# Graph layer on one core: source indices first, gather indices copied ahead, shared sums copied by ScalarE

## The chip, the cores and the metric

The kernel runs on one core of a Trainium2 chip. The metric is the device time of one execution in microseconds (us), lower is better. TensorE appears as PE, VectorE as DVE, ScalarE as ACT, GpSimd as POOL, and the queue that issues most transfers as SP.

## What is computed

The input x has 6,250 nodes of 256 features. There are 106,250 edges, given by two integer arrays `src` and `dst`, sorted by `dst`, with two numbers of weight per edge, of which the first is used.

```
h    = relu(layernorm(x))
e    = concat(h[src], h[dst]) @ W1 + b1
deg  = segment_sum(1, dst);  w = eig[:, 0];  s = segment_sum(|w|, dst) + 1e-8
mean = segment_sum(e, dst) / max(deg, 1)
av   = segment_sum(e * |w / s[dst]|, dst)
dx   = |segment_sum(e * (w / s[dst]), dst) - h|
out  = (concat(h, mean, av, dx) @ W2 + b2) * snorm
out  = relu(batchnorm(out, gamma, beta))
result = x + h + out
```

## The kernel before

The edges are cut into tiles of 128, four tiles to a group, 208 groups (g0 to g207), and six groups to a period (index `k`; the last period has four). For each tile POOL issues one indirect transfer that gathers 128 rows of h by source index. PE multiplies each group's gathered rows by a small selection matrix (L527, semaphore `passed`), ACT copies the product to `grp` (L705), PE turns it (L538, L539), and DVE adds it into the running sums `acc` (L910). While the groups of period k run, the six parts of block k-1 of 182 nodes are worked off: PE applies W1 and W2 (L545, L552), and DVE normalizes and combines (L922 to L926).

`acc` has two halves of 9 planes of 396 columns. The last 214 columns of a block's half are the first 214 of the next one's. In part 1 of each block, DVE first waits until all sums of the block are added, finishes the block before it, copies those shared sums to the other half (L957, `acc_shifted`), and then forms the inverses (L960 to L962). SP waits for `acc_shifted` before it loads further first sums into `acc`; DVE waits for it before the third group's addition of the period.

POOL's stream of gathers, in order: the first ten groups ("early", L411) gather rows of x itself, normalized afterwards by DVE and ACT (L983 to L996, L693). From g10 on POOL gathers rows of h from a buffer in HBM (L451) into a ring of three groups. Group g10 waits for the index copy of period 1, g12 for that of period 2 (`idx_ready`), and g13 and all later ones wait until the group three before has been summed by PE. The index copy of period k+1 (`stage`, L888) is made by DVE in the third group of period k.

Before the loop there is a prologue. SP loads src, dst and then x in 13 parts. POOL casts src, dst and the weights to float (L403 to L406), after a wait for both src and dst (`edges_loaded`). PE turns them (L470), and ACT copies them out (`take_edges`, L669) at the fifth of its 13 steps over x, source indices first. The first gather waits for the copies of the source indices. PE spreads the first dst of each run to all partitions (L475), which DVE needs in `take_records` (L764) at its fifth step. Meanwhile DVE and ACT normalize x: each of the 13 steps is statistics (L793, L806), root (L652), reciprocal (L799), shift (L813), and four activations (L659). After the last step DVE clears 1,926 columns of `acc` (L833) and starts on the early groups.

The change makes ACT wait for this in its part 1:

```
act.wait_ge(added, (j + 1) * (RUNS * GROUPS))
act.wait_ge(out_done, j)
act.activation(acc[:, 1 - b, :, 0:AHEAD], acc[:, b, :, NB:W], ACT.Copy).then_inc(acc_shifted, 1)
```

Of the kernel before, what the change touches and what calls it, by code (L numbers as in the profile page):

```python
# [9 lines left out]
ACT = mybir.ActivationFunctionType  # L10
AX_X = mybir.AxisListType.X

P = 128
# [3 lines left out]
RUNS = 2  # L17
RUN_TILES = 2
# [5 lines left out]
GROUPS = 6  # L24
# [6 lines left out]
REL, DST, ABS_W, W_ = 0, 1, 2, 3  # L31
# [4 lines left out]
def build(nc, x, src, dst, eig, snorm, W1, b1, W2, b2, gamma, beta, out):  # L36
# [31 lines left out]
    with ctx:  # L68
# [3 lines left out]
        def sem(name):  # L72
            return ctx.enter_context(nc.semaphore(name))
# [93 lines left out]
        small_loaded = sem("small_loaded")  # L167
        w_loaded = sem("w_loaded")
        edges_cleared = sem("edges_cleared")
        edges_loaded = sem("edges_loaded")  # L170
        eig_loaded = sem("eig_loaded")
        consts = sem("consts")
        edges_float = sem("edges_float")
# [70 lines left out]
        def super_of(s):  # L244
            return (SUPER, P) if s < supers else (1, tail_rows)
# [8 lines left out]
        def known(number, *values):  # L254
            return isinstance(number, int) and number in values
# [37 lines left out]

        @block.sync
        def _(sp):
            def load_edges(a, to):
                sp.dma_start(to[:, 0:full_rb, :], a[0:full_rb * P * P].rearrange("(r t e) -> t r e", r=full_rb, t=P)
                             ).then_inc(edges_loaded, 16)

            def load_edges_rest(a, to):  # L300
                sp.dma_start(to[0:rest_rows, full_rb, :],
                             a[full_rb * P * P:(full_rb * P + rest_rows) * P].rearrange("(t e) -> t e", e=P)
                             ).then_inc(edges_loaded, 16)
                sp.dma_start(to[rest_rows:rest_rows + 1, full_rb, 0:tail_edges],
                             a[(full_rb * P + rest_rows) * P:E].rearrange("(t e) -> t e", t=1)).then_inc(edges_loaded, 16)

            load_edges(src, raw_i[0])
            load_edges(dst, raw_i[1])
            sp.wait_ge(edges_cleared, 3)
            load_edges_rest(src, raw_i[0])  # L310
            load_edges_rest(dst, raw_i[1])
            for s in range(supers + 1):
                n, rows = super_of(s)
                sp.dma_start(xh[0:rows, super_chunks(s), :], super_rows(x, s)).then_inc(x_loaded[s], 16)
            sp.wait_ge(acc_zeroed, 1)
# [67 lines left out]
        def _(pool):  # L383
# [15 lines left out]
            pool.iota(seg_gen[:, :], [[1, segs]], base=1, channel_multiplier=0).then_inc(thresholds, 1)  # L399
            pool.memset(ring[:, :, D], 1.0).then_inc(ring_ones, 1)  # L400
            pool.memset(early_a[:, :, D], 1.0).then_inc(early_ones, 1)
            pool.wait_ge(edges_loaded, 16 * 6)
            pool.tensor_copy(raw_f[0], raw_i[0]).then_inc(edges_float, 1)  # L403
            pool.tensor_copy(raw_f[1], raw_i[1]).then_inc(edges_float, 1)
            pool.wait_ge(eig_loaded, 16 * 3)
            pool.tensor_copy(raw_f[2], eig_sb[:, :, :].rearrange("p r (e k) -> p r e k", k=2)[:, :, :, 0]  # L406
                             ).then_inc(edges_float, 1)

            def gather_early(g):
                for t in range(g * TILES, (g + 1) * TILES):  # L410
# [5 lines left out]
            pool.wait_ge(edges_copied, -(-rows_in // 4))  # L416
            for g in range(2 * RING):
                gather_early(g)
            pool.wait_ge(flag_ready, 1)
            pool.wait_ge(bases_set, 1)  # L420
            pool.memset(early_b[:, :, D], 1.0).then_inc(early_ones, 1)
# [38 lines left out]
        def _(pe):  # L460
            pe.wait_ge(consts, 5)
            fill = 0
            for a in range(3):
                pe.wait_ge(edges_float, a + 1)
                for first in range(0, rows_in, 4):
                    if fill >= 4:
                        pe.wait_ge(edges_copied, fill - 3)
                    for r in range(first, min(first + 4, rows_in)):
# [2 lines left out]
                                            raw_f[a][0:rows, r, :], ident[0:rows, 0:rows])  # L471
                    last.then_inc(edges_turned, 1)
                    fill += 1
            pe.wait_ge(edges_copied, fill)
            pe.matmul(bank[6][:, 0:all_runs], ones[0:1, :], edges_f[0:1, DST, 0:slots:RUN_TILES], start=True, stop=True  # L475
                      ).then_inc(base_spread, 1)
            pe.wait_ge(voted, 1)
            pe.matmul(bank[7][:, 0:1], ones[:, :], vote, start=True, stop=True).then_inc(vote_sum, 1)

# [154 lines left out]
        def _(act):  # L634
# [25 lines left out]
                                          scale=rstd[0:rows, c:c + 1])  # L660
                last.then_inc(h_ready, 1)

            def take_edges():
                fill = 0
                for to in (edges_src, edges_f[:, DST, :], edges_f[:, W_, :]):
                    for first in range(0, rows_in, 4):
                        m = min(4 * P, slots - first * P)
                        act.wait_ge(edges_turned, fill + 1)
                        act.activation(to[:, first * P:first * P + m], bank[fill % 4][:, 0:m], ACT.Copy  # L669
                                       ).then_inc(edges_copied, 1)  # L670
                        fill += 1
                act.wait_ge(edges_copied, fill)
                act.activation(edges_f[:, ABS_W, :], edges_f[:, W_, :], ACT.Abs).then_inc(edges_copied, 1)

            for s in range(supers + 1):
                root(s)
                if s == 4:
                    take_edges()
                if s:
                    normal(s - 1)  # L680
            normal(supers)
# [25 lines left out]
            def part(p, j, b):  # L707
                start, off, w = block_of(j)
                if p == 0:
                    act.wait_ge(h_turned, j + 1)  # L710
                    if not known(j, 0):
                        act.wait_ge(diff_ready, j)
                        act.wait_ge(h_used, j)
                    act.activation(h_blk[:, :, 0:w], feat_ps[:, :, 0:w], ACT.Copy).then_inc(h_copied, 1)  # L714
                if p == 1:
                    act.wait_ge(b_done, j + 1)
                    for h in range(HALVES):
                        last = act.activation(b_rows[:, h, 0:w], feat_ps[:, h, 0:w], ACT.Identity, bias=b1_t[:, h:h + 1])  # L718
# [23 lines left out]
        def _(dve):  # L742
# [6 lines left out]

            rel = edges_f[:, REL, :]  # L750
            dve.memset(acc[:, 0, :, 0:NB], 0.0).then_inc(acc_zeroed, 1)
            dve.memset(seg_at[:, :], 0).then_inc(prep, 1)
            chained[0] += 1
            for u in (0, 1):
# [61 lines left out]
            for s in range(supers + 1):  # L816
                statistics(s)
                if s:
                    inverse(s - 1)
                variance(s)  # L820
                if s:
                    offset(s - 1)
                if s == 0:
                    set_consts()
                if s == 4:
                    take_records()
                if s == 6:
                    cast_votes()
                if s == 8:
                    set_flag()  # L830
            inverse(supers)
            offset(supers)
            dve.memset(acc[:, 0, :, NB:W], 0.0).then_inc(acc_zeroed, 1)  # L833

            dve.wait_ge(edges_copied, 3 * (-(-rows_in // 4)) + 1)
            with dve.If(fast(dve) == 0):
# [107 lines left out]
            def part(p, j, b):  # L944
                start, off, w = block_of(j)
                to = [acc[:, b, v * PARTS:v * PARTS + HALVES, off:off + w] for v in range(SUMS)]
                deg, weight_abs, weight = [acc[:, b, v * PARTS + HALVES, off:off + w] for v in range(SUMS)]
                inv_deg, inv_abs = inv[:, 0, 0:w], inv[:, 1, 0:w]
                if p == 1:
                    if known(j, periods):  # L950
                        dve.wait_ge(added, all_runs)
                    else:
                        dve.wait_ge(added, (j + 1) * (RUNS * GROUPS))
                    if not known(j, 0):
                        finish(j - 1, 1 - b)
                    if not known(j, periods):
                        dve.tensor_copy(acc[:, 1 - b, :, 0:AHEAD], acc[:, b, :, NB:W]).then_inc(acc_shifted, 1)  # L957
                    if not known(j, 0):
                        dve.wait_ge(diff_ready, j)
                    dve.tensor_single_scalar(inv_deg, deg, 1.0, ALU.max)  # L960
                    step(j, 1, dve.tensor_single_scalar(inv_abs, weight_abs, SUM_EPS, ALU.add))
                    dve.reciprocal(inv[:, :, 0:w], inv[:, :, 0:w]).then_inc(rows_ready, 1)  # L962
                if p == 2:
                    dve.wait_ge(rows_ready, j + 1)
                    dve.wait_ge(b_ready, j + 1)
                    value(0, deg, inv_deg, j, 2, to[0], w).then_inc(val_ready, 1)
                if p == 3:
# [36 lines left out]
            def group(k, b, q):  # L1004
# [19 lines left out]
                        add(k * GROUPS + m, m, b)  # L1024
                else:
                    select(k, q + 1)
                if q == 2 and not known(k, periods):
                    stage(k + 1, 1 - b, rest * TILES if known(k, periods - 1) else per_period)
                if known(k, 1, 2):
                    for s in residual_at[k][q]:  # L1030
                        add_residual(s)

            dve.wait_ge(small_loaded, 64)
            early_statistics(0)
            early_statistics(1)
# [54 lines left out]
```

## Time and profile before

| | before |
|---|---|
| time, median of 3 runs | 1164.62 us (1163.49 to 1165.87) |
| time of the profiled execution | 1163.57 us |
| its span | 1161.4 us |
| busy share: PE, DVE, ACT, POOL | 69%, 59%, 18%, 70% |
| mean granted TensorE clock | 0.903 of full speed |

The span is the time from the first to the last instruction of the profiled execution; some 2.2 us of its time lie outside. A busy share is an average over the whole span. It does not say which engine sets the end; for that one reads what each engine waited for.

### The profile page before, as it was taken

How to read it: one execution, taken by the hardware profiler on the slowest of the kernel's cores; microseconds unless marked ns; L12 is line 12 of the kernel's file. 1: busy time of each engine (PE TensorE's matmuls, PEld its weight loads, DVE VectorE, ACT ScalarE, POOL GpSimd, SP SyncE). 2: the span in 40 equal slices, each digit the busy share in tenths (PEclk: the TensorE clock that was granted, in tenths of full speed). 3: DMA queues.
4: the chain of work that ended last, by engine and by line, in shares of the span. 5: the costliest groups of instructions: out<-in, count | busy, mean ns of one | idle time of the engine just before them, and what ended most of it. 6: DMA issues, size and time to landing. Idle time of an engine off the chain costs nothing.

```text
span 1161.4 us, 17923 instructions
## 1 busy us (share of the span) xinstructions
PE 806.1 (69%) x4997; PEld 622.8 (54%) x4997; DVE 682.8 (59%) x1783; ACT 207.5 (18%) x495; POOL 817.7 (70%) x853
## 2 busy tenths in 40 slices
PE   2047777877777777776777678677777777777774
PEld 1025555655555555555555566555555555555564
DVE  3878755555555555565555555555555555555565
ACT  4673011111111111111111111111111111111116
POOL 2774777777777777777777777777777777777700
PEclk9998899888888889999999988988888888899997
DMA  9963444444444454444444444445544444444306
GB/s 291 339 205 95 129 140 142 141 141 141 142 138 142 142 142 139 141 142 140 129 129 136 141 136 142 141 141 143 141 142 141 141 141 142 140 140 141 107 12 221
DMA packets 117123, 170.81 MB, mean 147 GB/s; under 512 B 16779, under 2 KB 90477, under 8 KB 117101
## 3 DMA queue, kind: packets, MB, share of 16 engines
q0 software_dynamic: 39936, 109.11, 32.1%
q1 hardware_dynamic: 75227, 60.58, 17.8%
q10 hardware_dynamic: 1938, 0.85, 0.3%
q8 instruction: 10, 0.16, 0.1%
q14 instruction: 12, 0.10, 0.0%
HBM read 156.84 MB, written 13.64 MB: 147 GB/s over the span
## 4 chain that ended last, share of the span: by engine, by line
POOL 28%; issue 23%; PE 18%; DMA 16%; DVE 7%; ACT 4%; DVEq 2%; SPq 0%; POOLq 0%; ACTq 0%
POOL ring L451 28%; DMA ring<-h_rows,idx 16%; PE bank L527 8%; PE bank L545 5%; PE bank L552 2%; DVEq L1013 2%; PE bank L538 2%; ACT y_t L737 1%; ACT y_t L659 1%; DVE acc L910 1%; PE bank L539 1%; DVE spread_b L925 1%; DVE stats L983 1%; DMA xh<-in_x 1%; ACT ring L693 1%
## 5 line engine op out<-in xcount | busy, mean ns | idle before, releaser
L451 POOL DMA_INDIRECT ring<-h_rows,idx x792 | 773.9, 977 | 255.4 <-issue 222.7
L527 PE MATMUL bank<-ring,sel 128*64 128x257 f32 x1608 | 248.0, 434 | 268.1 <-DMA ring<-h_rows,idx 244.8
L527 PEld LDWEIGHTS bank<-ring,sel 128*64 128x64 f32 x1608 | 110.8, 149 | 346.7 <-issue 211.4
L910 DVE TENSOR_TENSOR acc<-acc,bank 128x189 f32 x416 | 143.9, 346 | 168.0 <-issue 77.4
L705 ACT ACTIVATE grp<-bank 128x257 f32<-128x257 f32 x208 | 80.3, 386 | 817.6 <-PE bank L539 815.8
L925 DVE TENSOR_TENSOR spread_b<-spread_b,bank 128x364 f32<-128x364 f32 (+2 forms) x105 | 55.2, 526 | 221.9 <-PE bank L545 214.1
L545 PE MATMUL bank<-acc,w 128*128 128x182 f32 (+2 forms) x840 | 170.3, 362 | 0.0
L545 PEld LDWEIGHTS bank<-acc,w 128*128 128x128 f32 x840 | 162.0, 232 | 0.0
L552 PE MATMUL bank<-acc,w 128*128 128x182 f32 (+2 forms) x840 | 148.8, 321 | 1.4 <-ACT acc L723 1.4
L552 PEld LDWEIGHTS bank<-acc,w 128*128 128x128 f32 x840 | 130.9, 194 | 1.9 <-ACT acc L723 1.9
L538 PE MATMUL bank<-ident,grp 128*128 128x128 f32 x416 | 99.8, 326 | 33.3 <-DVE acc L910 33.1
L538 PEld LDWEIGHTS bank<-ident,grp 128*128 128x128 f32 x416 | 44.9, 151 | 129.3 <-issue 86.4
L539 PE MATMUL bank<-ident,grp 128*128 128x128 f32 x416 | 89.9, 302 | 0.0
L898 DVE TENSOR_TENSOR sel<-sel,edges_f 128x168 f32<-128x168 f32 x208 | 70.3, 338 | 29.3 <-DVE sel L895 6.7
L962 DVE RECIPROCAL inv<-inv 128x364 f32<-128x364 f32 (+2 forms) x35 | 83.5, 2385 | 1.2
L539 PEld LDWEIGHTS bank<-ident,grp 128*128 128x128 f32 x416 | 72.1, 217 | 0.0
L926 DVE TENSOR_TENSOR acc<-spread_b,inv 128x364 f32<-128x364 f32 (+2 forms) x105 | 56.2, 535 | 3.6
L922 DVE TENSOR_TENSOR spread_b<-b_rows,acc 128x364 f32<-128x364 f32 (+2 forms) x105 | 54.9, 523 | 0.8 <-ACT b_rows L718 0.7
L545 PE MATMUL bank<-h_blk,w 128*128 128x182 f32 (+2 forms) x280 | 52.7, 334 | 0.5 <-ACT h_blk L714 0.5
L895 DVE TENSOR_TENSOR sel<-nodes_iota,edges_f 128x84 f32<-128x84 f32 x208 | 50.4, 242 | 0.5 <-issue 0.5
L552 PE MATMUL bank<-h_blk,w 128*128 128x182 f32 (+2 forms) x280 | 48.4, 315 | 0.0
L545 PEld LDWEIGHTS bank<-h_blk,w 128*128 128x128 f32 x280 | 46.6, 206 | 0.7 <-ACT h_blk L714 0.7
(97 smaller groups left out, 530.0 us busy)
## 6 DMA issues: line engine op xcount, KB each, us to landing
acc<-first_sums SPq DMA_DIRECT2D x34, 819.0 KB, 5.4
ring<-h_rows,idx POOLq DMA_INDIRECT x792
xh<-in_x SPq DMA_DIRECT2D x12, 512.0 KB, 8.6
h_rows<-y_t SPq DMA_DIRECT2D x12, 512.0 KB
out<-xh SPq DMA_DIRECT2D x12, 512.0 KB
h_rows_sb<-h_rows SPq DMA_DIRECT2D x33, 182.0 KB
sn<-in_node_vec SPq DMA_DIRECT2D x33, 91.0 KB, 3.0
w<-in_L_gnn_W SPq DMA_DIRECT2D x1, 1024.0 KB
```

The source lines that it names most:

```text
L451: pool.indirect_dma_start(out=ring[:, q % RING * TILES + t, 0:D], out_offset=None, in_=h_dram, in_offset=bass.IndirectOffsetOnAxis(ap=idx[ ...
L527: last = pe.matmul(group_ps[q % 2][u * COLS:(u + 1) * COLS, :], sel[:, q % 2, t, :], early(g * TILES + t) if was_early else ring[:, q % RI ...
L538: pe.transpose(to[:, h * P:(h + 1) * P], grp[:, h * P:(h + 1) * P], ident[:, :])
L539: pe.matmul(to[:, HALVES * P:PARTS * P], grp[:, D:D + 1].to_broadcast([P, P]), ident[:, :], start=True, stop=True, skip_group_check=True). ...
L545: last = pe.matmul(to[:, ho, 0:w], weights[:, c * HALVES + h, ho * P:(ho + 1) * P], of[:, h, :], start=(start and h == 0), stop=(stop and ...
L552: last = pe.matmul(out_ps[:, ho, 0:w], w2[:, c * HALVES + h, ho * P:(ho + 1) * P], of[:, h, :], start=(c == 0 and h == 0 and ho == 0), sto ...
L705: act.activation(grp[:, :], group_ps[q % 2], ACT.Copy).then_inc(grp_kept, 1)
L898: dve.tensor_tensor(s[:, :, 1:SUMS, :], s[:, :, 0:1, :].to_broadcast([P, TILES, 2, WINDOW]), edges_f[:, ABS_W:W_ + 1, at].rearrange("p v t ...
L910: dve.tensor_tensor(to, to, turned[:, :, u, 0:SEL].rearrange("p h (v n) -> p v h n", v=SUMS), ALU.add).then_inc(added, 1)
L925: step(j, n + 1, dve.tensor_tensor(spread_b[:, :, 0:w], spread_b[:, :, 0:w], a_ps[v][:, :, 0:w], ALU.add))
L926: return dve.tensor_tensor(to, spread_b[:, :, 0:w], inverse_of.unsqueeze(1).to_broadcast([P, HALVES, w]), ALU.mult)
L962: dve.reciprocal(inv[:, :, 0:w], inv[:, :, 0:w]).then_inc(rows_ready, 1)
```

## The change

Source indices get a semaphore of their own and are loaded, cast, turned and copied out first. The dst load is issued behind the first two parts of x; POOL casts dst behind the first early group and the weights behind the second. ACT takes the source indices ahead of its first step over x, dst at the fifth step, the weights at the seventh. DVE's `take_records`, `cast_votes` and `set_flag` move one step later each, the clearing of `acc` moves to DVE's start, and the index copies of periods 1 and 2 move ahead of the loop. The copy of the shared sums moves from DVE to ACT.

```diff
@@ sync
-            load_edges(src, raw_i[0])
-            load_edges(dst, raw_i[1])
-            sp.wait_ge(edges_cleared, 3)
-            load_edges_rest(src, raw_i[0])
-            load_edges_rest(dst, raw_i[1])
+            load_edges(src, raw_i[0], src_loaded)
+            sp.wait_ge(edges_cleared, 2)
+            load_edges_rest(src, raw_i[0], src_loaded)
             for s in range(supers + 1):
+                if s == 2:
+                    load_edges(dst, raw_i[1], dst_loaded)
+                    load_edges_rest(dst, raw_i[1], dst_loaded)
@@ gpsimd
-            pool.wait_ge(edges_loaded, 16 * 6)
+            pool.wait_ge(src_loaded, 16 * 3)
             pool.tensor_copy(raw_f[0], raw_i[0]).then_inc(edges_float, 1)
-            pool.tensor_copy(raw_f[1], raw_i[1]).then_inc(edges_float, 1)
-            pool.wait_ge(eig_loaded, 16 * 3)
-            pool.tensor_copy(raw_f[2], eig_sb[:, :, :].rearrange("p r (e k) -> p r e k", k=2)[:, :, :, 0]
-                             ).then_inc(edges_float, 1)
...
             for g in range(2 * RING):
                 gather_early(g)
+                if g == 0:
+                    pool.wait_ge(dst_loaded, 16 * 3)
+                    pool.tensor_copy(raw_f[1], raw_i[1]).then_inc(edges_float, 1)
+                if g == 1:
+                    pool.wait_ge(eig_loaded, 16 * 3)
+                    pool.tensor_copy(raw_f[2], eig_sb[:, :, :].rearrange("p r (e k) -> p r e k", k=2)[:, :, :, 0]
+                                     ).then_inc(edges_float, 1)
@@ tensor
-            pe.wait_ge(edges_copied, fill)
-            pe.matmul(bank[6][:, 0:all_runs], ones[0:1, :], edges_f[0:1, DST, 0:slots:RUN_TILES], start=True, stop=True
-                      ).then_inc(base_spread, 1)
+                if a == 1:
+                    pe.wait_ge(edges_copied, fill)
+                    pe.matmul(bank[6][:, 0:all_runs], ones[0:1, :], edges_f[0:1, DST, 0:slots:RUN_TILES], start=True,
+                              stop=True).then_inc(base_spread, 1)
@@ scalar
+            take_edges(0, edges_src)
             for s in range(supers + 1):
                 root(s)
                 if s == 4:
-                    take_edges()
+                    take_edges(1, edges_f[:, DST, :])
+                if s == 6:
+                    take_edges(2, edges_f[:, W_, :])
+                    act.wait_ge(edges_copied, 3 * (-(-rows_in // 4)))
+                    act.activation(edges_f[:, ABS_W, :], edges_f[:, W_, :], ACT.Abs).then_inc(edges_copied, 1)
...
                 if p == 1:
+                    if not known(j, periods):
+                        act.wait_ge(added, (j + 1) * (RUNS * GROUPS))
+                        if not known(j, 0):
+                            act.wait_ge(out_done, j)
+                        act.activation(acc[:, 1 - b, :, 0:AHEAD], acc[:, b, :, NB:W], ACT.Copy).then_inc(acc_shifted, 1)
                     act.wait_ge(b_done, j + 1)
@@ vector
+            dve.memset(acc[:, 0, :, NB:W], 0.0).then_inc(acc_zeroed, 1)
...
-                if s == 4:
+                if s == 5:
                     take_records()
-                if s == 6:
+                if s == 7:
                     cast_votes()
-                if s == 8:
+                if s == 9:
                     set_flag()
             inverse(supers)
             offset(supers)
-            dve.memset(acc[:, 0, :, NB:W], 0.0).then_inc(acc_zeroed, 1)
...
-                    if not known(j, periods):
-                        dve.tensor_copy(acc[:, 1 - b, :, 0:AHEAD], acc[:, b, :, NB:W]).then_inc(acc_shifted, 1)
...
-                if q == 2 and not known(k, periods):
+                if q == 2 and not known(k, 0, 1, periods):
                     stage(k + 1, 1 - b, rest * TILES if known(k, periods - 1) else per_period)
...
+            stage(1, 1, per_period)
+            stage(2, 0, per_period)
             dve.wait_ge(small_loaded, 64)
             early_statistics(0)
```

## Rows read from the trace of the kernel before

**Rows 1.** The view of waits: engine and line waited for whom, total us, times, longest.

```profile
PE bank L527 <- DMA ring<-h_rows,idx: 244.8, 102, 5.1
POOL ring L451 <- issue: 222.7, 731, 0.3
POOL ring L451 <- PE bank L527: 20.5, 60, 2.5
ACT std L652 <- DVE mv L806: 7.4, 3, 4.6
```

**Rows 2.** Line L451 by itself: count, duration min/median/max in ns, first and last start.

```profile
L451 POOL DMA_INDIRECT ring<-h_rows,idx x792: 942/946/1996, 76.0 to 1104.0; - x198
```

**Rows 3.** Timeline of POOL: start us, duration us, work, and idle time before it.

```profile
12.38 0.93 POOL L403 CAST raw<-raw 128x896 f32<-128x896 int32 x1 [9.14 <-DMA raw<-in_dst]
...
25.37 1.13 POOL L411 DMA_INDIRECT ring<-in_x,edges_src  x1 [10.24 <-ACT edges_src L669]
...
97.92 1.11 POOL L451 DMA_INDIRECT ring<-h_rows,idx  x1 [12.20 <-DVE idx L888]
...
105.28 0.94 POOL L451 DMA_INDIRECT ring<-h_rows,idx  x1 [2.51 <-PE bank L527]
```

**Rows 4.** Timeline of POOL and DVE, gathers beside the copy: first, longest, last.

```profile
116.51 1.42 POOL L451 DMA_INDIRECT ring<-h_rows,idx  x1 [0.30 <-issue]
...
207.95 1.26 DVE L957 COPY acc<-acc 128x1926 f32<-128x1926 f32 x1
207.99 1.81 POOL L451 DMA_INDIRECT ring<-h_rows,idx  x1 [0.30 <-issue]
...
209.28 0.25 DVE L961 TENSOR_SCALAR inv<-acc 128x182 f32<-128x182 f32 x1
...
1095.57 1.49 POOL L451 DMA_INDIRECT ring<-h_rows,idx  x1 [0.30 <-issue]
```

**Rows 5.** Timeline of all engines, one period of the loop (k=15).

```profile
513.33 1.35 POOL L451 DMA_INDIRECT ring<-h_rows,idx  x1 [0.30 <-issue]
513.53 1.25 DVE L957 COPY acc<-acc 128x1926 f32<-128x1926 f32 x1
...
515.34 0.39 ACT L705 ACTIVATE grp<-bank 128x257 f32<-128x257 f32 x1 [2.82 <-PE bank L539]
...
517.48 0.79 DVE L910 TENSOR_TENSOR acc<-acc,bank 128x189 f32 x2
```

**Rows 6.** Timeline of PE around the sum of g10.

```profile
103.37 1.09 PE L527 MATMUL bank<-ring,sel 128*64 128x257 f32 x8
```

**Rows 7.** Timeline of DVE in the prologue and the early groups.

```profile
29.03 1.02 DVE L764 TENSOR_TENSOR edges_f<-edges_f,bank 128x832 f32<-128x832 f32 x1 [6.17 <-PE bank L475]
...
53.24 1.66 DVE L833 MEMSET acc<- 128x1926 f32 x1 [0.35 <-issue]
55.14 1.41 DVE L983 BATCH_NORM_STATS2 stats<-ring 128x6 f32<-128x256 f32 x4 [0.23 <-DVE acc L833]
```

**Rows 8.** Timeline of ACT in the prologue.

```profile
15.42 1.28 ACT L652 ACT_TABLE_LOAD   x1 [15.42 <-DVE mv L806]
...
52.41 2.55 ACT L659 ACTIVATE y_t<-xh,shift,rstd 128x256 f32<-128x256 f32 x5
```

**Rows 9.** Groups of ACT by form: busy us, mean ns of one.

```profile
L723 ACT ACTIVATE acc<-acc 128x364 f32<-128x364 f32 x33 | 16.5, 499 | 5.8 <-DVE acc L971 5.8
L673 ACT ACTIVATE edges_f<-edges_f 128x832 f32<-128x832 f32 x1 | 0.9, 896 | 0.0
```

**Rows 10.** Timeline of DVE and POOL, an L922 that begins just before a gather.

```profile
1101.09 0.53 DVE L922 TENSOR_TENSOR spread_b<-b_rows,acc 128x364 f32<-128x364 f32 x1
1101.12 1.32 POOL L451 DMA_INDIRECT ring<-h_rows,idx  x1 [0.30 <-issue]
```

**Rows 11.** Timeline of PE and POOL: PE's sum of g87, POOL's first gather of g90.

```profile
497.87 1.09 PE L527 MATMUL bank<-ring,sel 128*64 128x257 f32 x8
...
502.03 0.95 POOL L451 DMA_INDIRECT ring<-h_rows,idx  x1 [0.30 <-issue]
```

More of the change, by code:

```diff
@@ L169, in build @@
         edges_cleared = sem("edges_cleared")
-        edges_loaded = sem("edges_loaded")
+        src_loaded = sem("src_loaded")
+        dst_loaded = sem("dst_loaded")
         eig_loaded = sem("eig_loaded")
@@ L295, in _, with load_edges, load_edges_rest @@
         def _(sp):
-            def load_edges(a, to):
+            def load_edges(a, to, loaded):
                 sp.dma_start(to[:, 0:full_rb, :], a[0:full_rb * P * P].rearrange("(r t e) -> t r e", r=full_rb, t=P)
-                             ).then_inc(edges_loaded, 16)
-            def load_edges_rest(a, to):
+                             ).then_inc(loaded, 16)
+            def load_edges_rest(a, to, loaded):
                 sp.dma_start(to[0:rest_rows, full_rb, :],
                              a[full_rb * P * P:(full_rb * P + rest_rows) * P].rearrange("(t e) -> t e", e=P)
-                             ).then_inc(edges_loaded, 16)
+                             ).then_inc(loaded, 16)
                 sp.dma_start(to[rest_rows:rest_rows + 1, full_rb, 0:tail_edges],
-                             a[(full_rb * P + rest_rows) * P:E].rearrange("(t e) -> t e", t=1)).then_inc(edges_loaded, 16)
-            load_edges(src, raw_i[0])
-            load_edges(dst, raw_i[1])
-            sp.wait_ge(edges_cleared, 3)
-            load_edges_rest(src, raw_i[0])
-            load_edges_rest(dst, raw_i[1])
+                             a[(full_rb * P + rest_rows) * P:E].rearrange("(t e) -> t e", t=1)).then_inc(loaded, 16)
+            load_edges(src, raw_i[0], src_loaded)
+            sp.wait_ge(edges_cleared, 2)
+            load_edges_rest(src, raw_i[0], src_loaded)
             for s in range(supers + 1):
+                if s == 2:
+                    load_edges(dst, raw_i[1], dst_loaded)
+                    load_edges_rest(dst, raw_i[1], dst_loaded)
                 n, rows = super_of(s)
@@ L661, in normal, with take_edges @@
                 last.then_inc(h_ready, 1)
[L663 to L673, printed above, removed]
+            def take_edges(a, to):
+                for i, first in enumerate(range(0, rows_in, 4)):
+                    fill = a * (-(-rows_in // 4)) + i
+                    m = min(4 * P, slots - first * P)
+                    act.wait_ge(edges_turned, fill + 1)
+                    act.activation(to[:, first * P:first * P + m], bank[fill % 4][:, 0:m], ACT.Copy
+                                   ).then_inc(edges_copied, 1)
+            take_edges(0, edges_src)
             for s in range(supers + 1):
```

## Prediction

> **What bounds the kernel now.** I read the view of waits first. In the loop PE waits for gathered rows, 244.8 us in 102 waits, while POOL almost never waits for PE: the 60 idle times put down to PE sum to 20.5 us, which is 0.34 us each, and the issue gap that POOL shows between any two gathers is 222.7 / 731 = 0.305 us [rows 1]. So POOL issues gathers back to back. One gather costs 0.946 us (median) and the gap 0.305 us, together 1.25 us, so 5 us for a group of four [rows 2]. Next I followed POOL's timeline for the places where it does stand still [rows 3]: until 25.37 us for the source indices, 12.20 us before g12 for an index copy, and 2.51 us before g13 for PE's sum of g10. After 105.28 us it never stops: the 780 gathers from g13 to g207 end at 1104.95 us (last start 1104.0 plus 0.95 [rows 2]), 999.7 us, or 1.282 us each. Behind them lies a tail of 1161.4 - 1104.95 = 56.5 us of sums, dense products, batch norm and stores. The time is therefore: start of g13's first gather, plus 780 gathers, plus tail. Only what moves one of the three counts.
>
> The 780 gathers take 1.282 and not 1.25 us because some are lengthened. Comparing every gather with the DVE work beside it: all 33 L957 copies that run after 115 us have a lengthened gather beside them, the first of them with 1.42 us, the longest with 1.81, the last with 1.49 [rows 4]; typical is 1.35 us, a gather that begins 0.20 us before the copy and ends 0.10 us before the copy's end [rows 5]. Summed over the 33, the excess above 0.945 us is 13.3 us. The other lengthened gathers together have some 11.6 us more, beside DVE's additions and multiplications of two SBUF operands (L922, L926) and the residual additions.
>
> **The start.** g13 starts 0.82 us behind the end of the sum of g10 (104.46 to 105.28 [rows 3, 6]). That sum hangs on the chain of DVE, ACT and PE over the ten early groups, which begins when DVE is through the prologue at 55.14 us [rows 7], not on POOL: g10 and g11 had been gathered before POOL's 12.20 us of idle time began, at 85.7 us (97.92 - 12.20). So the index wait of 12.20 us is worth nothing by itself. If g12 is gathered at once, POOL only waits longer before g13. Likewise the first gather, which I expect near 14.5 us instead of 25.37 us, is worth nothing by itself.
>
> What the prologue gains is DVE's wait of 6.17 us for the spread bases [rows 7] and ACT's waits of 7.4 us for DVE's variances, which follow from it [rows 1]. In the new order: src lands some 2 to 3 us before the 12.38 us at which both had landed [rows 3]; cast 0.93, PE's transposes some 1.8, ACT's table load 1.28 [rows 8] and two copies of 832 columns together, 0.9 by the L673 of as many [rows 9], give source indices at about 14 us. ACT's first root follows then, at 14 to 15 us instead of 16.7 us, because the table is already loaded and x's first part also lands earlier. POOL casts dst after four gathers (14.5 + 5 us), so dst is turned at 22.3 us, where ACT reaches its fifth step. Copied at 23 to 24 us, spread by 25 us; DVE reaches the moved `take_records` at 22 to 24 us. Its wait shrinks from 6.17 to 1 to 3 us, and it resumes near 29 us instead of leaving this step at 32.8 us. cast_votes then holds ACT only about 1 us. ACT's last activation ends near 48.5 us instead of 54.96 [rows 8]. DVE also loses the clearing of `acc`, 1.66 us plus its 0.23 us wait [rows 7]; at its new place it lies in DVE's idle time ahead of x's first part. It gains two index copies, under 0.4 us. So the early chain starts about 7 us sooner. Bounds: 3.5 us (early gathers take bandwidth from the loads of x and DVE runs into them), 9 us (both waits vanish).
>
> In the chain itself the first L957 falls out, 1.25 us by [rows 5]. ACT's copy of the same sums has no row. From 364 columns in 0.499 and 832 in 0.896 us [rows 9] the slope is 0.85 ns a column, so 1,926 columns take 0.896 + 1094 x 0.00085 = 1.82 us (below, 1.26 as on DVE; above, 2.2, for nine short rows instead of one long one). It stands between ACT's `grp` copy and its `b_rows` and may delay the next early normalization a little, so I count 1.0 us. g13 starts 8 us sooner, at about 97 us.
>
> **The loop.** DVE's copy leaves, 34 x 1.26 us, and DVE is not the bound, so the 43 us are worth nothing as DVE time. Their worth is the lengthening of the gathers, 13.3 us. L957 is a 32-bit copy from SBUF to SBUF, and the page "SBUF — State Buffer" of the Trainium skill (section "SBUF: two separate sides", the trap named there) says that such a copy locks GpSimd out of a shared port pair, so that descriptors of its gathers wait until the copy ends; it gives 115 ns behind the copy's end. The trace agrees on the lock and not on that figure: the gather ends 0.10 us before the copy does [rows 5]; by the page's figure the 33 gathers would be some 33 x 0.2 = 7 us longer than they are. ACT has ports of its own by the same page (section "Who interferes with whom"). Here the 104 gathers above 0.97 us all stand beside DVE work, and the 33 copies of L723, which ACT makes from SBUF to SBUF in the same loop [rows 9], do not single out gathers of their own.
>
> What comes to DVE's vacated place is L960 and L961, 0.24 and 0.25 us. They block too: at 207.99 us the gather takes 1.81 us, though the copy ended at 209.21 us, 1.22 us into it [rows 4]. But a short one hurts only if it covers a sensitive moment about 0.1 us into the gather: the L922 that begins 0.03 us before a gather adds 0.37 us [rows 10], while those that begin just after a gather starts add at most 0.1. In 29 of 31 periods after 150 us the vacated place begins 0.02 to 0.34 us after the gather's start, so the pair ends by 0.85 us into it and costs next to nothing.
>
> ACT's copy sits behind the `grp` copy (ends 515.73 [rows 5]) and ends near 517.5 us. DVE's L910 of the third group now waits for it instead of for L962, so it starts at about 517.6 instead of 517.48 [rows 5], while POOL is 0.4 us earlier. That shifts L922 by half a microsecond against the gathers. Replaying all 33 periods with the shift gives 0.5 to 1.6 us in total for a copy of 1.6 to 1.9 us, and 3 to 6 us for 2.0 to 2.2. I take 1. The load of first sums behind `acc_shifted` goes out some 3 us later; it has a period of 30 us until it is needed. PE ends each sum at least 3.07 us before POOL begins the gathers into its ring slot (the tightest of all groups [rows 11]), and 0.82 us between the two are needed, as g13 shows. That leaves 2.25 us, so no wait appears there. Loop: -13.3 + 1.0 = -12.3 us. The tail holds no changed instruction: 0.
>
> **Sum.** 1163.57 - 7.0 - 1.0 - 12.3 = 1143.3 us for an execution like the profiled one, which lay 1.05 us under the median, so 1144.3 us in the median. I say 1144.
>
> **Rivals.**
> First, the lock is handed on: L960, L961 and L922, in their new places, meet the sensitive moment in most periods. For it: the 0.37 us [rows 10] times 33 is 12.2 us, as much as is won. Against it: the phases worked out above. Time: 1144 + 12 = 1156. Chance 0.16.
> Second, the start gains nothing: dst comes late behind four gathers, or early gathers slow the loads of x, so DVE's wait stays and only L957 and the clearing fall out (-2.9 us). For it: DVE's resumption hangs on a chain of four engines. Time: 1164.6 - 2.9 - 12.3 = 1149.4, or 1151 with a partial loss in the lock too. Chance 0.14.
> Third, slower: ACT's copy delays `grp_kept` or the third addition so far that PE sums late and POOL waits for a ring slot in every period. The start and the lock together win 20.3 us, 0.6 us for each of 33 periods; the spare time is at least 2.25 us. It decides once PE's sum comes 2.9 us later than now, with a copy of 1.8 + 2.9 = 4.7 us. One of 5.2 us would cost 33 x 1.1 = 36 us, less 20: 1180. Chance 0.04.
> The rest, 0.66, is my forecast with its own range 1139 to 1150: the start at 9 us and the lock whole give 1141, contention elsewhere (11.6 us of it, whose phases also move) is worth 2 to 3 us either way, and the start at 3.5 us gives 1148.
>
> The range for 8 in 10 takes in the second rival and the first: 1138 to 1157. A difference of 0.2% (2.3 us) is what a measurement of this kernel can tell. Faster 0.94, same 0.02, slower 0.04.
>
> **What the new profile would show.** POOL's first gather near 14.5 us. DVE's wait for the spread bases under 3 us. The early statistics begin near 48 us. g12 follows g11 without a gap, then POOL waits some 15 us for PE's sum of g10, and g13 starts near 97 us. The L451 group sheds about 12 us of busy time, and the 780 gathers take about 987 us. ACT's new copy takes 1.8 us. The distance from the last gather to the end stays at 56.5 us. I am wrong if gathers beside L960, L961 or L922 are lengthened in most periods, if DVE waits for x in the prologue, or if POOL shows waits for PE above 0.3 us in the loop.

## The result and the profile after

| | before | after |
|---|---|---|
| median | 1164.83 us (4 runs) | 1154.64 us (4 runs, 1153.33 to 1156.69) |
| span of the profiled execution | 1161.4 us | 1153.1 us |
| busy DVE, ACT, POOL | 682.8, 207.5, 817.7 us | 653.6, 263.5, 805.6 us |

The ratio is 0.9921, 95% interval 0.9908 to 0.9935. The kernel is faster by 0.8%, some 9 us, where I had forecast 20 us. The time lies inside the stated range of 1138 to 1157 us; some 11 us of the gain that I had forecast are missing.

The view of waits of the kernel after (engine and line waited for whom, total us, times, longest us), beside [rows 1]:

```profile
PE bank L533 <- DMA ring<-h_rows,idx: 246.8, 146, 3.3
POOL ring L456 <- issue: 232.7, 764, 0.3
POOL ring L456 <- PE bank L533: 36.7, 28, 22.5
PE bank L533 <- POOLq L444: 29.9, 1, 29.9
ACT std L658 <- DVE mv L820: 5.2, 4, 3.4
```

The loop is still bound by POOL. New are a single wait of POOL for PE of 22.5 us, and a single wait of PE for POOL's sequencer of 29.9 us. L444 is POOL's last signal before its loop, `pool.sem_inc(ring_ones, 1)`.

The gathers as one group (line, engine, operation, count, busy us, mean ns, idle time before), which had 773.9 us busy before:

```profile
L456 POOL DMA_INDIRECT ring<-h_rows,idx x792 | 761.5, 962 | 269.4 <-issue 232.7
```

POOL's timeline after, beside [rows 3] (start us, duration us, work, idle before):

```profile
8.47 0.93 POOL L405 CAST raw<-raw 128x896 f32<-128x896 int32 x1 [5.23 <-DMA raw<-in_src]
...
13.22 1.12 POOL L409 DMA_INDIRECT ring<-in_x,edges_src  x1 [3.82 <-ACT edges_src L674]
...
71.58 0.94 POOL L456 DMA_INDIRECT ring<-h_rows,idx  x1 [6.26 <-PE bank L533]
...
108.77 0.94 POOL L456 DMA_INDIRECT ring<-h_rows,idx  x1 [22.53 <-PE bank L533]
```

The first gather goes out 12.15 us sooner. g12 (not shown; it follows g11 without a gap) no longer waits for its indices. But g13 starts at 108.77 us, 3.5 us later than before, and not 8 us sooner. The gathers from g13 on end at 1096.31 us: 987.5 us for 780, against 999.7. From there to the end there are 56.8 us, against 56.5. So the span's difference is made of +3.5 at the start, -12.2 in the loop, +0.3 in the tail: -8.4 us, and 8.3 are measured.

Where the start went is to be seen on the four engines and SP's queue. DVE after, beside [rows 7]:

```profile
26.16 1.02 DVE L778 TENSOR_TENSOR edges_f<-edges_f,bank 128x832 f32<-128x832 f32 x1 [1.21 <-PE bank L481]
...
49.94 1.40 DVE L994 BATCH_NORM_STATS2 stats<-ring 128x6 f32<-128x256 f32 x4
```

ACT after, beside [rows 8]; its last line normalizes the first two early groups:

```profile
10.71 1.28 ACT L674 ACT_TABLE_LOAD   x1 [10.71 <-PE bank L475]
12.01 0.93 ACT L674 ACTIVATE edges_src<-bank 128x512 int32<-128x512 f32 x2
12.95 1.28 ACT L658 ACT_TABLE_LOAD   x1
...
47.37 2.55 ACT L665 ACTIVATE y_t<-xh,shift,rstd 128x256 f32<-128x256 f32 x5
...
53.82 4.04 ACT L701 ACTIVATE ring<-ring,e_shift,e_rstd 128x256 f32<-128x256 f32 x8
```

PE after, its first sums:

```profile
67.08 3.70 PE L533 MATMUL bank<-ring,sel 128*64 128x257 f32 x16 [29.92 <-POOLq L444]
```

DVE starts on the early groups 5.2 us sooner than at 55.14 us, and the first two groups stand normalized at 57.86 us. PE lets them lie until 67.08 us. Before, it began at 63.09 us:

```profile
59.02 4.04 ACT L693 ACTIVATE ring<-ring,e_shift,e_rstd 128x256 f32<-128x256 f32 x8
63.01 0.93 SPq L336 DMA_DIRECT2D w<-in_L_gnn_W  x2
63.09 3.70 PE L527 MATMUL bank<-ring,sel 128*64 128x257 f32 x16 [23.05 <-ACT ring L693]
```

For the kernel after, the chain of work that ended last (start us, length us, what) says what PE waited for:

```profile
53.75 12.22 DMA h_rows<-y_t
...
66.00 0.49 POOLq L291
...
66.96 0.03 POOLq L444
...
67.08 2.00 PE bank L533 x8
```

The last store of h to HBM is issued at 53.75 us and lands 12.22 us later. POOL waits for all stores (`pool.wait_ge(h_stored, 16 * (supers + 1))`) and only then gives its signal. The signal is meant for the slow path, in which POOL refills a column of the ring, but PE waits for it in the fast path too.

The kernel before had the same wait, and there too it was the last one. Its stores had landed at about 62 us, and POOL gave its signal at 62.99 us. PE's first sum needs only group g0 (`pe.wait_ge(early_ready, g + 1)`), and the rows of g0 stood normalized at 61.10 us, half way through the ACT row above. The profile names ACT as the one PE waited for, because ACT ended the second group at 63.06 us, between the signal and PE's start; PE didn't need that group yet. In all seven kernels in which PE waits for the signal it starts 0.09 to 0.10 us behind it. So the signal held PE back by some 1.8 us before and by some 11 us after.

### The profile page after: what moved, and what is told of

The parts are those of the page before. It is cut to its first block, busy times and chain, and to the rows that moved or that the text cites. A ratio compares the mean times of both kernels' runs of the same rounds, so it can differ in the third digit from the quotient of the medians.

```text
span 1153.1 us, 17987 instructions
## 1 busy us (share of the span) xinstructions
PE 807.0 (70%) x4997; PEld 629.8 (55%) x4997; DVE 653.6 (57%) x1749; ACT 263.5 (23%) x530; POOL 805.6 (70%) x853
## 4 chain that ended last, share of the span: by engine, by line
POOL 41%; issue 28%; PE 10%; DMA 9%; DVE 6%; ACT 3%; SPq 1%; DVEq 1%; POOLq 0%; ACTq 0%
POOL ring L456 41%; DMA ring<-h_rows,idx 8%; PE bank L533 4%; PE bank L551 2%; PE bank L558 1%; ACT y_t L750 1%; ACT y_t L665 1%; DMA h_rows<-y_t 1%; PE bank L544 1%; DVE stats L994 1%; DVE acc L923 1%; DMA xh<-in_x 1%; PE bank L545 0%; DVE stats L807 0%; DVE xh L988 0%
## 5 line engine op out<-in xcount | busy, mean ns | idle before, releaser
L456 POOL DMA_INDIRECT ring<-h_rows,idx x792 | 761.5, 962 | 269.4 <-issue 232.7
L533 PE MATMUL bank<-ring,sel 128*64 128x257 f32 x1608 | 238.9, 420 | 278.3 <-DMA ring<-h_rows,idx 246.8
L923 DVE TENSOR_TENSOR acc<-acc,bank 128x189 f32 x416 | 145.8, 351 | 309.2 <-PE bank L545 199.2
L544 PE MATMUL bank<-ident,grp 128*128 128x128 f32 x416 | 100.7, 328 | 17.0 <-DVE acc L923 16.8
L938 DVE TENSOR_TENSOR spread_b<-spread_b,bank 128x364 f32<-128x364 f32 (+2 forms) x105 | 55.3, 526 | 96.0 <-PE bank L551 88.4
L545 PE MATMUL bank<-ident,grp 128*128 128x128 f32 x416 | 92.1, 308 | 0.0
L728 ACT ACTIVATE acc<-acc 128x1926 f32<-128x1926 f32 x34 | 61.3, 1802 | 0.1
L939 DVE TENSOR_TENSOR acc<-spread_b,inv 128x364 f32<-128x364 f32 (+2 forms) x105 | 56.2, 535 | 3.6
L551 PE MATMUL bank<-h_blk,w 128*128 128x182 f32 (+2 forms) x280 | 56.9, 353 | 0.5 <-ACT h_blk L722 0.5
L935 DVE TENSOR_TENSOR spread_b<-b_rows,acc 128x364 f32<-128x364 f32 (+2 forms) x105 | 55.2, 526 | 0.2
L551 PEld LDWEIGHTS bank<-h_blk,w 128*128 128x128 f32 x280 | 50.6, 220 | 0.7 <-ACT h_blk L722 0.7
```

The source lines that it names most:

```text
L456: pool.indirect_dma_start(out=ring[:, q % RING * TILES + t, 0:D], out_offset=None, in_=h_dram, in_offset=bass.IndirectOffsetOnAxis(ap=idx[ ...
L533: last = pe.matmul(group_ps[q % 2][u * COLS:(u + 1) * COLS, :], sel[:, q % 2, t, :], early(g * TILES + t) if was_early else ring[:, q % RI ...
L544: pe.transpose(to[:, h * P:(h + 1) * P], grp[:, h * P:(h + 1) * P], ident[:, :])
L545: pe.matmul(to[:, HALVES * P:PARTS * P], grp[:, D:D + 1].to_broadcast([P, P]), ident[:, :], start=True, stop=True, skip_group_check=True). ...
L551: last = pe.matmul(to[:, ho, 0:w], weights[:, c * HALVES + h, ho * P:(ho + 1) * P], of[:, h, :], start=(start and h == 0), stop=(stop and ...
L923: dve.tensor_tensor(to, to, turned[:, :, u, 0:SEL].rearrange("p h (v n) -> p v h n", v=SUMS), ALU.add).then_inc(added, 1)
```

## The experiments

Nine kernels ran. Each ratio is against the kernel before on the same chip.

**1. The signal no longer gates PE.** PE waits for the second signal only in the slow path. DVE waits for the store of the first sums, which the signal had covered too.

```diff
                 pe.wait_ge(gen_kept, segs + 1)
+                pe.wait_ge(ring_ones, 2)
...
-            pe.wait_ge(ring_ones, 2)
+            pe.wait_ge(ring_ones, 1)
...
             dve.wait_ge(small_loaded, 64)
+            dve.wait_ge(gen_stored, 16)
```

> The kernel after, but PE starts its first sum without POOL's last signal (which comes behind the wait for all stores of h). Theory 1, the signal is the gate: PE's first sum starts near 58 us instead of 67.1, when ACT has normalized the first two groups; g13 starts near 99.6 instead of 108.8; time 1154.6 - 9.2 = 1145.4. Theory 2, the early chain is late for another reason (the order on SP's queue, DVE's or ACT's own work): 1154 to 1155, g13 stays near 108.

Measured: 1145.57 us, ratio 0.9839 (0.9820 to 0.9859). PE's first sum and g13's first gather:

```profile
56.22 1.98 PE L534 MATMUL bank<-ring,sel 128*64 128x257 f32 x8 [19.04 <-ACT ring L702]
```

```profile
97.96 0.95 POOL L456 DMA_INDIRECT ring<-h_rows,idx  x1 [15.26 <-PE bank L534]
```

PE now waits for ACT's rows, and g13 starts 10.8 us sooner. PE starts 10.9 us sooner: 5.0 us because the rows of g0 are ready sooner than in the kernel before (56.08 instead of 61.10 us), 4.0 us by which the signal had moved back, and the 1.8 us that it had already cost before. Theory 1 holds, but that its time was met to 0.2 us is in part luck: g13 came 1.6 us earlier than expected, because PE starts behind the first group and not behind the first two, and the 780 gathers took 992.0 us in the profiled execution, 4.5 more than in the kernel after (this execution lay 2.8 us above the median).

**2. The same edit in the kernel before.**

> The kernel before without the same gate. There ACT's normalization of the first two groups ended at 63.07 us and PE started at 63.09, and the stores had landed at about 62.2. Theory 1: both ends lay together, so 0 to -0.5 us, 1164.5. If the early chain had slack elsewhere: more than -2 us.

Measured: 1162.37 us, ratio 0.9989 (0.9976 to 1.0002). PE's first sum begins at 61.25 us, as soon as the first group alone is normalized, and g13 starts at 103.65, 1.6 us sooner. That is more than the 0.5 us I had set, because I had taken the profile's word that PE waited for both groups; the time, 1.3 us less, can't be told from nothing. In the kernel before the signal hid 1.8 us of PE's start.

**3. The last 16 early gathers behind the stores.**

```diff
+            pool.wait_ge(h_stored, 16 * (supers + 1))
             for g in range(2 * RING, EARLY):
                 gather_early(g)
-            pool.wait_ge(h_stored, 16 * (supers + 1))
```

> The kernel after, but POOL issues the last 16 early gathers (g6 to g9) only once all stores of h have landed. Theory 1a, the stores land late because the earlier gathers' rows (16 x 131 KB at about 0.35 MB/us, some 6 us) compete with them: stores landed near 60 us instead of 66, PE's first sum near 61, g13 near 103, time about 1149. Theory 1b, the stores are late because SP issues dst and x later: stores still near 65 us, time about 1154.

Measured: 1156.00 us, ratio 0.9927 (0.9908 to 0.9945): no gain. SP's next load, which waits for all stores too, and PE's first sum:

```profile
62.44 0.93 SPq L338 DMA_DIRECT2D w<-in_L_gnn_W  x2
```

```profile
67.49 3.45 PE L533 MATMUL bank<-ring,sel 128*64 128x257 f32 x16 [30.38 <-POOLq L444]
```

In the kernel after that load goes out at 67.00 us. So the stores landed 4.6 us sooner with 16 gathers fewer beside them, as theory 1a says, and neither theory's time came, because my edit had also put the signal behind those 16 gathers. It was a flaw of the experiment, mended in the next.

**4. The signal ahead of the late gathers.**

```diff
             pool.wait_ge(h_stored, 16 * (supers + 1))
...
             pool.sem_inc(ring_ones, 1)
+            for g in range(2 * RING, EARLY):
+                gather_early(g)
```

> The kernel after; POOL waits for the stores of h before g6, as in after_late_gathers, but gives its signal to PE directly behind that wait, ahead of the 16 late gathers. In after_late_gathers the stores had landed 4.5 us sooner than in the kernel after (SP's next load at 62.4 instead of 67.0), yet PE's first sum began at 67.5: if that was because the signal stood behind the 16 gathers, PE's first sum starts near 62.5 here, g13 near 104.2, time 1154.6 - 4.5 = 1150. If late gathers hold the chain themselves: 1154 or more.

Measured: 1151.64 us, ratio 0.9893 (0.9876 to 0.9910). PE and POOL:

```profile
63.55 3.69 PE L533 MATMUL bank<-ring,sel 128*64 128x257 f32 x16 [26.50 <-POOLq L442]
```

```profile
104.74 0.95 POOL L456 DMA_INDIRECT ring<-h_rows,idx  x1 [3.73 <-PE bank L533]
```

PE starts 3.5 us sooner than in the kernel after and g13 4.0 us sooner; the time lies 1.6 us above the 1150 expected. The landing of the stores sets the start, and the early gathers set part of that landing: it came some 4 us sooner here (SP's next load at 63.15 instead of 67.00 us), with 16 gathers held back.

**5. Experiments 1 and 3 together.**

> Both edits. Theory 1: with the gate gone the landing of the stores no longer sets the chain, so late gathers add nothing, and those of g8 and g9 come too close to their use: 1145.4 to 1147. If the stores' landing still set something in the chain: below 1144.

Measured: 1148.61 us, ratio 0.9862 (0.9842 to 0.9882). PE starts at 56.42 us, as in experiment 1, but g13 only at 100.11, 2.2 us later than there, with a wait of 1.34 us left of 15.26. With the signal gone the stores set nothing in the chain, and late gathers only take POOL's lead away. The time is 1.6 us above the upper end expected, though the intervals overlap with those of experiment 1.

**6. The copy on ACT alone, in the kernel before.** L957 is taken out and ACT's copy of the change put in; nothing else.

```diff
-                        dve.tensor_copy(acc[:, 1 - b, :, 0:AHEAD], acc[:, b, :, NB:W]).then_inc(acc_shifted, 1)
...
+                        act.activation(acc[:, 1 - b, :, 0:AHEAD], acc[:, b, :, NB:W], ACT.Copy).then_inc(acc_shifted, 1)
```

> The kernel before with one part of the change alone: ACT copies the shared sums. Theory of the lock: the gathers beside the copy fall back to 0.95 us, 780 gathers take 987.5 us as in the kernel after instead of 999.7, and the early chain loses one copy (1 us): 1164.8 - 13.2 = 1151.6. Rival, the kernel after got its faster loop from another phase of the engines: between 1155 and 1164.

Measured: 1150.83 us, ratio 0.9892 (0.9872 to 0.9913). Gathers as a group:

```profile
L451 POOL DMA_INDIRECT ring<-h_rows,idx x792 | 761.4, 961 | 256.2 <-issue 232.7 <-PE bank L527 12.1 <-DVE idx L893 11.5
```

773.9 us busy became 761.4, and the 780 gathers took 987.2 us. The copy alone brings more than the whole change does. The 1 us expected in the early chain didn't come: g13 started at 106.13 us, 0.85 later than before. Of this, 0.37 us is PE's first sum, which began at 63.46 us; here the profile itself names POOL's signal (L439) as the one PE waited for.

**7. The start part alone: the kernel after with the copy on DVE.**

```diff
-                        act.activation(acc[:, 1 - b, :, 0:AHEAD], acc[:, b, :, NB:W], ACT.Copy).then_inc(acc_shifted, 1)
...
+                        dve.tensor_copy(acc[:, 1 - b, :, 0:AHEAD], acc[:, b, :, NB:W]).then_inc(acc_shifted, 1)
```

> The kernel after with the copy back on DVE, that is the start part of the change alone. If the start part costs 3.5 us (g13 at 108.8 instead of 105.3) plus 1 us that the copy had hidden: 780 gathers at about 1000 us, time 1167 to 1169, slower than the kernel before. Rival, the start part is neutral: 1164 to 1165.

Measured: 1168.69 us, ratio 1.0042 (1.0025 to 1.0058); g13 at 109.55 us, 780 gathers 1000.4 us. Everything else in the change makes the kernel slower by 0.4%.

**8. DVE copies twice, in the kernel before.**

```diff
+                        dve.tensor_copy(acc[:, 1 - b, :, 0:AHEAD], acc[:, b, :, NB:W]).then_inc(copied_once, 1)
+                        dve.wait_ge(copied_once, j + 1)
                         dve.tensor_copy(acc[:, 1 - b, :, 0:AHEAD], acc[:, b, :, NB:W]).then_inc(acc_shifted, 1)
```

> The kernel before with DVE making each of the 34 copies twice, one after the other; the second writes the same values. Theory of the lock: the gather beside them ends with the second copy, each of 33 is longer by 1.2 to 1.3 us: +40 to +43 us, about 1206. Rival, the gathers are lengthened by traffic or by a fixed delay, and DVE has time to spare: 0 to +3 us, 1165 to 1168.

Measured: 1193.93 us, ratio 1.0259 (1.0236 to 1.0282). The timelines of DVE and POOL in one period:

```profile
527.17 1.26 DVE L958 COPY acc<-acc 128x1926 f32<-128x1926 f32 x1
528.46 1.27 DVE L960 COPY acc<-acc 128x1926 f32<-128x1926 f32 x1
```

```profile
527.01 1.32 POOL L452 DMA_INDIRECT ring<-h_rows,idx  x1 [0.31 <-issue]
528.63 1.70 POOL L452 DMA_INDIRECT ring<-h_rows,idx  x1 [0.30 <-PE bank L528]
```

The first gather ends at 528.33 us, just before the first copy does (528.43). The next one meets the second copy, from 528.46 to 529.73 us, and takes 0.75 us too long. It is so in 25 of the 33 periods; in the other 8 one gather begins just after the first copy and runs beside both, for 2.14 to 2.43 us. The excess over all gathers rose from 26.9 to 55.3 us, 0.86 us a period and not 1.2 to 1.3. In the rows above, 0.17 us of the second copy fell into the pause between the gathers, and the second gather ended 0.60 us behind the copy, so some 0.35 us of its usual 0.95 had run beside it; what is left of 1.27 us is 0.75. Of the 30.9 us of time, 28.4 are these; in the profiled execution g13 also started 3.6 us later. The rival is refuted.

**9. Residual additions later, on top of experiment 1.**

```diff
-            residual_at = {1: [[0], [half], [1], [half + 1], [2], [half + 2]],
-                           2: [[3], [half + 3], [4], [half + 4], [5], [half + 5, supers]]}
+            residual_at = {1: [[], [], [], [0], [half, 1], [half + 1, 2]],
+                           2: [[half + 2], [3], [half + 3, 4], [half + 4], [5], [half + 5, supers]]}
```

> after_no_gate, with DVE's residual additions of x and h (1.22 us each) taken out of the groups g6, g7 and g8 and done later in the same two periods; same work in all. If DVE's work between the first sums and g10's sum sets g13's start: three additions less, g13 at 98.0 - 3.7 = 94.3, time 1145.6 - 3.7 = 1142. If ACT or PE sets it: 1145 to 1146. If DVE, with more additions in period 2, then holds PE: above 1146.

Measured: 1144.48 us, ratio 0.9840 (0.9822 to 0.9858). g13 starts at 95.56 us, 2.4 us sooner than in experiment 1. So DVE's work has a part in g13's start once the signal is gone, though not for the whole 3.7 us. In time this kernel and that of experiment 1 can't be told apart, and the 1142 us expected didn't come.

## Why the prediction was wrong

**The bound: right.** POOL's stream sets the end. The three counts (g13's start, 780 gathers, tail) add up to the measured span within 0.1 us.

**The loop: right in its sum.** Forecast -12.3 us, measured -12.2, and -12.5 with the copy alone (experiment 6). ACT's copy takes this long:

```profile
L728 ACT ACTIVATE acc<-acc 128x1926 f32<-128x1926 f32 x34 | 61.3, 1802 | 0.1
```

1.80 us against 1.82 worked out from two shorter rows [rows 9]. One period of the loop after, beside [rows 5]:

```profile
513.20 0.24 DVE L971 TENSOR_SCALAR inv<-acc 128x182 f32<-128x182 f32 x1
513.35 0.30 DVE L972 TENSOR_SCALAR inv<-acc 128x182 f32<-128x182 f32 x1
513.37 0.95 POOL L456 DMA_INDIRECT ring<-h_rows,idx  x1 [0.30 <-issue]
...
514.36 1.80 ACT L728 ACTIVATE acc<-acc 128x1926 f32<-128x1926 f32 x1
...
514.62 0.95 POOL L456 DMA_INDIRECT ring<-h_rows,idx  x1 [0.30 <-issue]
...
516.58 0.85 DVE L923 TENSOR_TENSOR acc<-acc,bank 128x189 f32 x2 [0.47 <-ACT acc L728]
...
518.09 0.54 DVE L935 TENSOR_TENSOR spread_b<-b_rows,acc 128x364 f32<-128x364 f32 x1
518.37 1.08 POOL L456 DMA_INDIRECT ring<-h_rows,idx  x1 [0.30 <-issue]
```

The gathers beside ACT's copy take 0.95 us. The gathers beside L971 and L972 are longer by some 0.3 us in all, and L923 now waits for ACT, as forecast. L935 (L922 before) lengthens a gather by 0.13 us here. The first rival, the lock handed on, did not come in its size. One of my signs of being wrong did come in part: by a count over both traces 33 gathers are lengthened beside L935, 5.1 us in all, against 22 with 2.7 us beside L922 before. Beside L939 (L926 before) it is 8 with 1.9 us, against 19 with 4.7. The two shifts nearly cancel, and I had worked out neither.

One reading of the prediction isn't borne out. It put the 1.81 us of the gather at 207.99 us down to L960 and L961. In the kernel before, 29 of the 33 gathers beside a copy had begun before the copy, and each ended 0.10 us before the copy's end. The four that began after the copy's start ([rows 4] has two of them) each ended 0.60 us behind its end, and so does the second gather of experiment 8. That is a second pattern of the copy itself; that L960 and L961 add to it isn't shown. The term that rests on it was next to nothing, so the sum doesn't change. The same four gathers make the 7 us that the prediction worked out from the page's 115 ns too large: 29 x 0.2 less 4 x 0.5 is some 4 us.

**The prologue's own times: right in the main.** First gather 13.22 us (14.5 forecast), DVE's wait for the bases 1.21 us (1 to 3), end of ACT's activations 49.9 us (48.5), DVE's early statistics 49.94 us (about 48). I had counted on one table load; the trace shows a second, of 1.28 us, at 12.95 us, because the first activation is now a copy and the square roots follow. It moved the first root from 13 to 14.24 us, which still lies in the 14 to 15 forecast.

**One term of the start was mis-sized.** I had counted 7 us up to the early statistics, and 5.2 came. DVE's last step over x ended 5.0 us sooner (47.86 instead of 52.89 us), as the shorter waits had promised. The other 1.9 us of my sum, the clearing of `acc` (1.66) and the wait behind it (0.23), gave 0.2. At this place DVE's sequencer reads the flag of the fast path, which takes about 1 us. Before, the clearing ran beside that reading; after, DVE stands still instead. The reading in the chain of the kernel before, the same in the chain of experiment 1, and DVE's idle time in the kernel after:

```profile
52.81 0.98 DVEq L290
```

```profile
47.80 1.02 DVEq L291
```

```profile
49.77 0.26 DVE L901 COPY idx<-edges_src 128x24 int32<-128x24 int32 x2 [1.91 <-issue]
```

**The step that failed** is the one that reads: the sum of g10 "hangs on the chain of DVE, ACT and PE over the ten early groups, which begins when DVE is through the prologue at 55.14 us, not on POOL". The chain has a second entrance. PE also waits for POOL's signal, and this for the landing of all stores of h. I had looked at whether POOL's gathers were in time, and not at the signals that POOL gives between them. In the kernel before this second entrance was already the later one: the rows of g0 were ready at 61.10 us, the signal came at 62.99. The view of waits put PE's wait down to ACT, which happened to end at the same time; only the code shows what PE needs. In the kernel after the rows are ready at 55.90 us and the signal comes at 66.98.

The 5.2 us won in the prologue were therefore worth nothing; with the signal gone they came out, together with the 4 us by which the signal had moved back and the 1.8 us that it had cost before (experiment 1, 9 us of time). In that run g13 starts 7.3 us sooner than in the kernel before, where I had forecast 8. That nearness is partly luck: with the signal off in both kernels (experiments 1 and 2) it is 5.7 us.

Why the signal moved back, from 63 to 67 us, is shown in part. The early gathers have a share in it: with 16 of them held back the stores landed 4.6 us sooner in experiment 3 and some 4 us sooner in experiment 4. This is the sense in which starting the gathers sooner made the start slower. The bytes alone don't give these figures. The queues moved 19.1 MB in the first 62.2 us before, when the stores had landed, and 20.5 MB in the first 66.0 us after; that is 306 and 311 GB/s. At that rate the extra 1.46 MB, 11 gathers of 131 KB, are an estimated 4.7 us, but 16 gathers would be 6.7 us by the same estimate, and 4.6 and 4 were measured. With no gather running between 50 and 60 us, experiment 4's queues moved 380 GB/s up to 55 us and only 141 GB/s from there to 60, and its last stores landed at about 62 us. Besides, SP got its stores out more slowly. Its stores of h before and after (count, duration min/median/max in ns, first and last start in us):

```profile
L320 SPq DMA_DIRECT2D h_rows<-y_t x13: 325/372/3033, 26.5 to 55.0; - x13
```

```profile
L322 SPq DMA_DIRECT2D h_rows<-y_t x13: 1415/1817/4306, 29.1 to 53.8; - x13
```

The last store was issued as soon as its rows were ready before (54.98 us), and 3.8 us behind them after (53.75 against 49.92). The order of SP's queue, theory 1b of experiment 3, is thus not excluded as a part of it; no run changed it alone.

**In the chain** I had counted 1.0 us less for the missing copy. From PE's first sum to g13 it took 42.2 us before and 41.7 after, so 0.5 us. But this term isn't settled: with the copy alone (experiment 6) it took 42.7 us, 0.5 more than before, and with everything but the copy (experiment 7) also 42.7, 1.0 more than in the kernel after. The same move cost 0.5 us in one kernel and gained 1.0 in the other. ACT does the copy between two steps of the same chain, which may be the reason; no run shows it.

**The rivals.** In number the first rival came nearest (1156 us), and that is chance: its cause, the lock handed on, would have cost the loop 12 us, and the loop gained what was forecast. The second rival (start gains nothing, 1149.4 us) had the right place with another mechanism: it had DVE held in the prologue, which did not happen, and it ended 5 us too low. No rival had the start become later.

## What to carry to other kernels

- Before a stall is shortened, list every wait of the engine that ends it, in the code and not in the profile alone. The profile names one releaser for a wait. Here it named ACT, which ended 0.03 us before PE began, and the signal 0.10 us before was the one that counted.
- Work that an engine no longer does is only a gain if nothing ran beside it. The clearing covered the reading of a flag, and 0.2 of its 1.9 us came out.
- If transfers are the scarce thing in a stretch, issuing one kind sooner can make another land later (here some 4 us, for 16 gathers). Ask which landing is waited for.
- A change of several parts wants each part run alone. The copy alone gave 1.1%, the rest alone cost 0.4%, and the whole change with PE's wait for the signal taken off gave 1.6%.

## What the hardware showed that I had not expected

- POOL's sequencer runs far ahead of its gathers. In the kernel before the signal came at 62.99 us, though it stands behind gathers that POOL issued until 75.7 us. In experiment 3 the 16 late gathers began at 61.67 us and the signal behind them reached PE at 67.49 us, when POOL was in the fifth: the sequencer ran 11 gathers ahead, not 16. It seems to be bounded at twelve. In experiment 3 its next instruction behind the 16 gathers (L291) began at 66.41 us, 0.03 us after the fourth of them ended, with twelve to go. In the kernel before (40.67 and 60.67 us) and in the kernel after (50.30 us) an instruction of the sequencer also begins right behind a gather's end with twelve to go. What bounds it wasn't tried.

```profile
61.67 0.95 POOL L409 DMA_INDIRECT raw<-in_x,edges_src  x1 [16.27 <-DMA h_rows<-y_t]
...
65.44 0.94 POOL L409 DMA_INDIRECT raw<-in_x,edges_src  x1 [0.30 <-issue]
66.69 0.95 POOL L409 DMA_INDIRECT raw<-in_x,edges_src  x1 [0.30 <-issue]
...
80.47 0.95 POOL L409 DMA_INDIRECT raw<-in_x,edges_src  x1 [0.30 <-issue]
```

- A lone short copy by ACT as its first work costs a table load of its own, 1.28 us, before the one for the square root.
- A copy by DVE from SBUF to SBUF (1.26 us) lengthens the gather beside it in one of two ways: a gather that begins before the copy ends 0.10 us before the copy's end (29 of 33), and one that begins after the copy's start ends 0.60 us behind it (4 of 33). The copies are not lengthened: all 34 took 1.25 to 1.28 us, also where the gather had begun first. The page "SBUF — State Buffer" of the Trainium skill (section "Who interferes with whom") says that the pair of ports is held for a whole instruction and the other side blocks until then. The two rows of experiment 8 agree roughly: the first gather got through only in the last 0.10 us of its copy, the second 0.60 us behind the second copy.
